# Attention scores issued six units ahead, behind the transposes of their slot, and the low part of W3 computed on VectorE

### What is the reference?

```python
x = _layernorm(x + _L0_attn_ref(x, ...))                  # linear attention, elu + 1 features
q, k, v = fp8_round(x) @ W_Q + b_Q, fp8_round(ctx) @ W_K + b_K, fp8_round(ctx) @ W_V + b_V
scores = jnp.einsum('bqhd,bkhd->bhqk', q, k) / 8.0
pattern = softmax(where(causal, scores, -1000.0))
x = _layernorm(x + einsum('bkhd,bhqk->bqhd', v, pattern) . W_O + b_O)
topv, topi = jax.lax.top_k(x @ Wg.T, 2); w = softmax(topv)
h = silu(x @ W1[e] + b1[e]) * (x @ W2[e] + b2[e])         # for the chosen experts e
x = _layernorm(x + sum over e of w[e] * (h @ W3[e] + b3[e]))
```

### Which lines change?

The scores are issued six units ahead (LOOK) where they were four ahead, and stand behind both transposes of the slot and the side jobs of its even unit. The probabilities, minima and sums get eight buffers (BUFS) where they had four, and GpSimd multiplies in place, so that the second buffer set is gone; the SBUF size is the same. The PSUM banks of the scores stay four. GpSimd's side jobs stand one or two units later. After the rounds the low part of W3 is computed on VectorE, ahead of its read of the gate logits; it was on GpSimd. ScalarE rounds one W3 part between its two reads of the transposed rows.

```diff
+LOOK = 6
+BUFS = 8
-        prob, pnorm = view(0, 4, SEQ), view(0, 4, SEQ)
+        prob = view(0, BUFS, SEQ)
@@ TensorE, run
-                    if u + 4 < UNITS or r.ahead:
-                        scores(r, u + 4)
                     transposes(r, u)
                     for job, k in r.slot(u):
                         product(r, job, k)
                     transposes(r, u + 1)
+                    if u + LOOK < UNITS or r.ahead:
+                        scores(r, u + LOOK)
                     if n == 0 and (p >= 1 or r.tail):
                         weighted(r, p - 1)
@@ ScalarE
-                wait_past(act, g_n, r.i, UNITS, u - 3)
+                wait_past(act, p_t, r.i, UNITS, u - BUFS + 1)
...
-                    if u + 4 < UNITS or r.ahead:
-                        exps(r, u + 4)
+                    if u + LOOK < UNITS or r.ahead:
+                        exps(r, u + LOOK)
...
-            for e in range(NE // 2, NE):
+                if (job, k) == ("x2T", 0):
+                    round_w3(NE // 2)
+            for e in range(NE // 2 + 1, NE):
                 round_w3(e)
@@ VectorE
-                    if u + 2 < UNITS or r.ahead:
-                        row_inv(r, u + 2)
+                    if u + LOOK - 2 < UNITS or r.ahead:
+                        row_inv(r, u + LOOK - 2)
...
-                    if u + 4 < UNITS or r.ahead:
-                        row_min(r, u + 4)
+                    if u + LOOK < UNITS or r.ahead:
+                        row_min(r, u + LOOK)
...
+            def w3_rest(e):
+                part = slice(e * FC * DIM, (e + 1) * FC * DIM)
+                ve.wait_ge(r_w3h, e + 1)
+                V.tensor_tensor(w3L[:, part], w3_raw[:, part], w3H[:, part].bitcast(F32), ALU.subtract).then_inc(r_w3l, 1)
...
             for _, job, k in r.table:
+                if job == "gate":
+                    for e in range(NE):
+                        w3_rest(e)
                 read(r, job, k)
@@ GpSimd
-                    G.tensor_scalar(pnorm[:, u % 4, 0:n], prob[:, u % 4, 0:n], sinv[:, u % 4:u % 4 + 1], 1.0,
-                                    ALU.mult, ALU.mult).then_inc(g_n, 1)
+                    b = u % BUFS
+                    G.tensor_scalar(prob[:, b, 0:n], prob[:, b, 0:n], sinv[:, b:b + 1], 1.0, ALU.mult, ALU.mult).then_inc(g_n, 1)
...
-            for e in range(NE):
-                part = slice(e * FC * DIM, (e + 1) * FC * DIM)
-                po.wait_ge(r_w3h, e + 1)
-                G.tensor_tensor(w3L[:, part], w3_raw[:, part], w3H[:, part].bitcast(F32), ALU.subtract).then_inc(r_w3l, 1)
```

More of the change, by code:

```diff
@@ L235, in decoder_kernel @@
         V_s = view(0, 2, TT, P)
-        prob, pnorm = view(0, 4, SEQ), view(0, 4, SEQ)
-        smin, ssum, sinv = view(0, 4), view(0, 4), view(0, 4)
+        prob = view(0, BUFS, SEQ)
+        smin, ssum, sinv = view(0, BUFS), view(0, BUFS), view(0, BUFS)
         PT = [view(0, TT, SEQ) for _ in range(4)]
         wO_raw = PT[0].rearrange("p a b -> p (a b)").rearrange("p (a b) -> p a b", b=DIM)
-        stage_w = [prob.rearrange("p a b -> p (a b)"), pnorm.rearrange("p a b -> p (a b)")]
+        stage_w = [prob[:, n * BUFS // 2:(n + 1) * BUFS // 2].rearrange("p a b -> p (a b)") for n in range(2)]
         w1_sb, w2_sb = view(1, NE * DC * FF), view(1, NE * DC * FF)
@@ L579, in transposes @@
                 for j in range(t + 1):
-                    last = nc.tensor.transpose(PS[:, 4 + e, j * P:(j + 1) * P], pnorm[:, u % 4, j * P:(j + 1) * P], ident)
+                    last = nc.tensor.transpose(PS[:, 4 + e, j * P:(j + 1) * P], prob[:, u % BUFS, j * P:(j + 1) * P], ident)
                 last.then_inc(p_t, 1)
@@ L621, in _ @@
                 product(prologue(), job, k)
-            for u in (0, 2):
+            for u in range(0, LOOK, 2):
                 scores(prologue(), UNITS + u)
@@ L745, in exps @@
                 n = (unit(u)[1] + 1) * P
-                wait_past(act, g_n, r.i, UNITS, u - 3)
+                wait_past(act, p_t, r.i, UNITS, u - BUFS + 1)
                 act.wait_ge(d_min, at(r.i, UNITS, u + 1))
-                A(prob[:, u % 4, 0:n], PS[:, u % 4, 0:n], ACT.Exp, bias=smin[:, u % 4:u % 4 + 1], scale=-1.0,
-                  accum_out=ssum[:, u % 4:u % 4 + 1]).then_inc(a_e, 1)
+                b = u % BUFS
+                A(prob[:, b, 0:n], PS[:, u % 4, 0:n], ACT.Exp, bias=smin[:, b:b + 1], scale=-1.0,
+                  accum_out=ssum[:, b:b + 1]).then_inc(a_e, 1)
             def z_rows(r, p):
@@ L784, in _ @@
                     k_exp_relu(prologue(), k)
-            for u in range(4):
+            for u in range(LOOK):
                 exps(prologue(), UNITS + u)
@@ L947, in row_min @@
                 ve.wait_ge(p_s, at(r.i, UNITS, u + 1))
-                V.tensor_reduce(smin[:, u % 4:u % 4 + 1], PS[:, u % 4, 0:n], AX_X, ALU.min).then_inc(d_min, 1)
+                V.tensor_reduce(smin[:, u % BUFS:u % BUFS + 1], PS[:, u % 4, 0:n], AX_X, ALU.min).then_inc(d_min, 1)
             def row_inv(r, u):
                 ve.wait_ge(a_e, at(r.i, UNITS, u + 1))
-                V.reciprocal(sinv[:, u % 4:u % 4 + 1], ssum[:, u % 4:u % 4 + 1]).then_inc(d_inv, 1)
+                V.reciprocal(sinv[:, u % BUFS:u % BUFS + 1], ssum[:, u % BUFS:u % BUFS + 1]).then_inc(d_inv, 1)
             def z_rest(r, p):
@@ L1055, in _ @@
                     V.tensor_scalar(wQ, wQ, -1.0 / HD ** 0.5, None, ALU.mult).then_inc(s_wscaled, 1)
-            for u in range(4):
+            for u in range(LOOK):
                 row_min(r, UNITS + u)
-            for u in range(2):
+            for u in range(LOOK - 2):
                 row_inv(r, UNITS + u)
@@ L1317, in run @@
                     wait_alone(po, d_inv, at(r.i, UNITS, u + 1))
-                    G.tensor_scalar(pnorm[:, u % 4, 0:n], prob[:, u % 4, 0:n], sinv[:, u % 4:u % 4 + 1], 1.0,
-                                    ALU.mult, ALU.mult).then_inc(g_n, 1)
-                    if r.tail and u == 12:
+                    b = u % BUFS
+                    G.tensor_scalar(prob[:, b, 0:n], prob[:, b, 0:n], sinv[:, b:b + 1], 1.0, ALU.mult, ALU.mult).then_inc(g_n, 1)
+                    if r.tail and u == 14:
                         out_rstd(r)
[L1322 to L1328, removed]
+                    if u in range(26, 30):
+                        x1_plus_bias(r, u - 26)
+                    if r.ahead and u in range(36, 40):
+                        x_plus_bias(r, u - 36)
+                    if r.ahead and u in range(40, 44):
+                        context_add(r, u - 40)
+                    if r.ahead and u == 45:
                         lin_rstd(r)
-                    if r.ahead and u in (50, 51):
-                        context_subtract(r, 2 * u - 100)
-                        context_subtract(r, 2 * u - 99)
+                    if r.ahead and u in (52, 53):
+                        context_subtract(r, 2 * u - 104)
+                        context_subtract(r, 2 * u - 103)
             for n in range(TT):
```

### Where does the old version spend its time?

One profiled execution on the slowest core, in us unless ns is written; L12 is line 12 of the kernel. 1 busy time (PEld: TensorE's weight loads), 2 busy tenths in 40 slices (PEclk: granted clock), 3 DMA queues, 4 the chain that ended last, 5 costly groups with the idle time before them and its releaser, 6 DMA issues.

```text
span 1612.0 us, 31156 instructions
## 1 busy us (share of the span) xinstructions
PE 1339.6 (83%) x8670; PEld 878.0 (54%) x8671; DVE 1067.5 (66%) x2702; ACT 672.7 (42%) x1803; POOL 630.7 (39%) x1028
## 2 busy tenths in 40 slices
PE   4589999899799799899889898832999999999920
PEld 2355665575576476576566565531566666665610
DVE  5767667567667667757756766568566666666647
ACT  1356555546545546636645656521111111111122
POOL 1134325324424424423523524344344444444445
PEclk9799999999999999999999999965999999999965
DMA  4200000000000000000000000533111111111156
GB/s 149 82 1 14 27 14 15 29 14 14 29 14 14 29 14 15 28 2 27 28 3 27 1 1 14 181 136 142 42 46 46 47 48 46 46 46 46 46 195 234
DMA packets 48990, 78.65 MB, mean 49 GB/s; under 512 B 6736, under 2 KB 29776, under 8 KB 48464
## 3 DMA queue, kind: packets, MB, share of 16 engines
q1 hardware_dynamic: 41936, 58.04, 10.7%
q0 software_dynamic: 6912, 18.88, 3.7%
HBM read 59.22 MB, written 17.69 MB: 48 GB/s over the span
## 4 chain that ended last, share of the span: by engine, by line
PE 67%; DVE 14%; issue 8%; ACT 3%; POOL 3%; DMA 3%; SPq 1%; DVEq 0%; POOLq 0%; ACTq 0%
PE PS L659 15%; PE PS L592 9%; PE PS L682 7%; PE PS L570 6%; PE PS L580 6%; PE PS L510 6%; PE PS L453 3%; PE PS L501 2%; PE PS L673 2%; PE PS L573 2%; PE PS L446 2%; PE PS L474 2%; DMA arena<-x_rows 2%; DVE w3H L956 2%; PE PS L488 2%
## 5 line engine op out<-in xcount | busy, mean ns | idle before, releaser
L1318 POOL TENSOR_SCALAR arena<-arena 128x512 f32<-128x512 f32 (+3 forms) x512 | 274.7, 541 | 495.7 <-DVE arena L952 491.8
L748 ACT ACTIVATE arena<-PS,arena 128x512 f32<-128x512 f32 (+3 forms) x512 | 269.4, 529 | 151.6 <-DVE arena L948 143.4
L948 DVE TENSOR_REDUCE arena<-PS 128x1 f32<-128x512 f32 (+3 forms) x512 | 243.2, 478 | 51.0 <-PE PS L573 50.9
L659 PE MATMUL PS<-arena 128*128 x572 | 270.8, 596 | 0.7 <-DVE arena L1186 0.7
L580 PE MATMUL PS<-cst,arena 128*128 128x128 f32 x1280 | 216.5, 283 | 39.1 <-POOL arena L1318 31.4
L570 PE MATMUL PS<-w3L 64*128 64x512 f32 (+3 forms) x1536 | 190.8, 354 | 18.1 <-issue 16.9
L767 ACT ACTIVATE arena<-PS 128x512 f32<-128x512 f32 (+3 forms) x256 | 112.3, 439 | 183.8 <-PE PS L580 182.2
L580 PEld LDWEIGHTS PS<-cst,arena 128*128 128x128 f32 x1280 | 145.2, 145 | 71.0 <-POOL arena L1318 43.4
L826 ACT ACTIVATE hTH<-PS 128x512 fp32r<-128x512 f32 x71 | 42.4, 597 | 323.7 <-PE PS L673 323.7
L570 PEld LDWEIGHTS PS<-w3L 64*128 64x128 f32 x1536 | 116.4, 188 | 79.9 <-issue 59.0
L592 PE MATMUL PS<-arena 128*64 128x512 f32 (+3 forms) x1024 | 156.9, 448 | 1.8 <-DVE w3L L866 1.1
(11 more groups left out here) (158 smaller groups left out, 2277.8 us busy)
## 6 DMA issues: line engine op xcount, KB each, us to landing
arena<-expert_rows SPq DMA_DIRECT2D x16, 512.0 KB, 4.1
arena<-in_xT SPq DMA_DIRECT2D x8, 512.0 KB, 3.6
arena<-in_cT SPq DMA_DIRECT2D x8, 512.0 KB, 4.8
arena<-in_x SPq DMA_DIRECT2D x8, 512.0 KB, 3.5
x_rows<-arena SPq DMA_DIRECT2D x8, 512.0 KB, 3.2
arena<-in_W3T SPq DMA_DIRECT2D x1, 4096.0 KB, 14.8
arena<-in_W1T SPq DMA_DIRECT2D x4, 1024.0 KB, 17.7
arena<-in_b SPq DMA_DIRECT2D x2, 2048.0 KB, 10.3
```

The source lines that it names most:

```text
L659: last = mm(PS[:, bank + h, :], xgT[:, h, k * P:(k + 1) * P], w_e[:, k * FF:(k + 1) * FF], start=k == 0, stop=k == DC - 1)
L748: A(prob[:, u % 4, 0:n], PS[:, u % 4, 0:n], ACT.Exp, bias=smin[:, u % 4:u % 4 + 1], scale=-1.0, accum_out=ssum[:, u % 4:u % 4 + 1]).then_i ...
L948: V.tensor_reduce(smin[:, u % 4:u % 4 + 1], PS[:, u % 4, 0:n], AX_X, ALU.min).then_inc(d_min, 1)
L1318: G.tensor_scalar(pnorm[:, u % 4, 0:n], prob[:, u % 4, 0:n], sinv[:, u % 4:u % 4 + 1], 1.0, ALU.mult, ALU.mult).then_inc(g_n, 1)
```

### What were the times without the change?

| what | value |
|---|---|
| median of 3 runs | 1621.2 us (1620.19 to 1624.54) |
| profiled execution, its time | 1613.79 us |
| its span in the profile | 1612.0 us |
| granted clock over the span | 0.935 |
| TensorE busy | 1339.6 us (83%) |
| VectorE busy | 1067.5 us (66%) |
| ScalarE busy | 672.7 us (42%) |
| GpSimd busy | 630.7 us (39%) |
| TensorE busy from 120 to 960 us, in the rounds | 760.4 of 840 us |
| TensorE busy from 1080 to 1130 us, routing | 10.2 of 50 us |

### What happened to the run time?

The kernel now needs 13.5% more time.

| what | before | after |
|---|---|---|
| median | 1622.1 us (4 runs, 1620.19 to 1624.54) | 1839.7 us (4 runs, 1837.77 to 1844.63) |
| ratio | | 1.1345, 95% interval 1.1316 to 1.1375 |
| span of the profiled execution | 1612.0 us | 1836.2 us |
| granted clock over the span | 0.935 | 0.888 |
| TensorE busy | 1339.6 us | 1443.4 us |

What follows compares the result with a forecast made beforehand. TensorE was taken to bound the rounds and VectorE the end behind them. From 1621.2 us, 9 us off behind the rounds and 3 us off in the rounds gave 1609 us, range 1582 to 1632 us.

Steps and rivals of the forecast that it cites:

- What bounds the rounds: In the attention rounds: TensorE bounds, busy 760 of 840 us.
- Looking six units ahead: In the rounds: GpSimd's rows get two more units, removing most of the transposes' wait, 27 us in eight rounds.
- a new round trip: In the rounds: bank 5's copy waits behind both minima; about 1 us at three places a round, 24 us in eight.
- The allowance that side jobs fill the gaps: In the rounds: of eight to ten gaps a round, side jobs and slack cover all but three.
- The strongest way to the other side: In the rounds: full microsecond at eight places every round, 64 us against 36 gained, 1649 us; no chance of its own.
- Behind the rounds, 9 us off: After the rounds: W3 subtractions moved from GpSimd to VectorE, norm and comparison faster, subtractions put back, sum 9 us off.
- The norm: Behind the rounds: VectorE's four norm instructions fall from 9.47 to 1.6 us with GpSimd idle, 7.8 us off.
- the comparisons: Behind the rounds: the comparison at L1103, 4.95 us beside GpSimd's subtractions, falls by about 4 us.
- the subtractions: Behind the rounds, before the gate logits: eight on VectorE, at most 9.8 us in 7.35 us, put 2 to 3 us back.

### Why was the prediction wrong?

The main cause of the measured outcome is the order of the programs in the attention rounds. TensorE issues the scores of the unit six ahead last in its slot, but VectorE and ScalarE, which work through their programs in order, take that unit's minimum and exponential in the same slot, ahead of VectorE's copy of the odd unit's transposes out of PSUM bank 5 and ahead of the next reads of side jobs (the projections and other products that stand between the units and go through banks 6 and 7). They stand still until the scores are there, the finished side jobs and transposes stay unread, and TensorE in turn waits for those reads. With the scores put back in front of the transposes, and all else as changed, the kernel took 1584.9 us instead of 1839.7. With TensorE's new order kept and only the readers (minimum, exponential and the reciprocal) put back to their old distance, four units ahead, it took 1604.6 us. In the changed kernel VectorE waited 266 us for the scores in an 840 us stretch where it had waited 46.

The Trainium skill (PSUM — Partial Sum Buffer, Engine vs sequencer instructions) says that the queues of ScalarE, VectorE and GpSimd are strictly first in, first out. By that rule a read behind a minimum can't pass it, and this case's timeline agrees: a side job finished at 572.96 us was read at 575.56 us, though ScalarE stood idle until 574.88 us: an exponential comes first in its program, and it waited for its minimum.

Point by point:

- What bounds the rounds: TensorE, busy 760 of 840 us. Right for the kernel before, and the reason why a stall of TensorE counts in full.
- Looking six units ahead takes away the transposes' wait for GpSimd's rows, worth 27 us. Right in mechanism: over the whole kernel that wait was 31.4 us before, 6.9 us in the changed kernel and 0.7 us with the scores put back in front. The kernel with the W3 part alone took 1611.9 us, with six units ahead, eight buffers and the scores in front 1584.9 us, 27 us less (26 us by the executions that the ratio uses). That the sizes agree so closely is in part luck: the 27 us came from 7.1 rounds in the stretch, which holds 6.75 (108 full-width minima, 16 a round), and the wait for the copy of bank 5 rose by 8 us in that kernel (6.8 to 14.4 us).
- The scores behind the transposes make a new round trip through both minima and the copy of bank 5, charged at 3 us a round, 24 us in all. This is the step that failed, in size and in reach. The mechanism was seen on one bank of one engine only. Even that wait was priced too low: TensorE's wait for the copy of bank 5 rose from 6.8 us (13 times) to 61.8 us (77 times) over the whole kernel, so 55 us at 64 more places, eight a round, where three were charged. Left out was that every read of a side job on VectorE and ScalarE stands behind the same minima and exponentials; both taken behind those reads brought the kernel from 1839.7 to 1675.8 us, 164 us. With the copy and the reads of K and Q also moved ahead of the minima the kernel fell to 1652.1 us, 24 us less, and a further 47.5 us went, to 1604.6 us, when the readers no longer asked for scores of their own slot at all. These steps were taken one on top of another, so each size holds only in this order.
- The allowance that side jobs fill the gaps had the wrong sign. A side job needs its bank read before the next one, so it adds a wait to the chain instead of hiding one: from 120 to 960 us TensorE waited 83 us for reads of side jobs where it had waited 21 us.
- TensorE's clock was in no term. In the stretch from 120 to 960 us it was granted 0.98 before and 0.90 after. The clock has two levels, 1.2 and 2.4 GHz. Cut into slices of 4 us, the stretch has 17 of 210 slices at a mean of 0.55 or less where it had 1. The Trainium skill (TensorE: Matmul & The Clock Gate, Part 1: The HAM clock gate) gives the lower level as that of an idle engine; the traces agree in that more time is spent at it where TensorE stands idle more. Of the 224 us of span, 120 are idle time of TensorE and 104 are a longer busy time for the same products. Most of the 104 us go with the clock: in the slices at 1.00 TensorE was busy 0.121 us per matmul instruction before and 0.126 us after, in the slices at 0.55 or less 0.21 us after. The difference at 1.00, some 22 us over the 4484 instructions of the stretch, is not explained by any run. With the readers four ahead the clock was 0.96 and TensorE busy 1345.2 us over the span. So clock and busy time come back with the stalls removed; the longer busy time nearly doubles the price of the idle time.
- The strongest way to the other side, 1649 us, priced the round trip at a full microsecond in eight places of every round, 64 us. For that wait it was nearly right (55 us at eight more places a round), but it priced no other and fell 191 us short.
- Behind the rounds, 9 us off: right in mechanism and nearly in size, 11.1 us in the traces and 11 us with the W3 part alone. The norm gained 8.1 us, the comparisons 4.1 us and a conversion 0.6 us, and the subtractions put back 1.6 us, where 2 to 3 were charged.

### What carries over to other kernels?

When an instruction is moved within one engine's program, list what its readers' programs have ahead of and behind the reader, and check that all the programs name the shared work in the same order; a reader asked for early blocks everything behind it, whatever it belongs to. If the producer must be late, keep the readers a slot further back than the producer: that alone was worth 235 us here (1839.7 to 1604.6 us). Price a new chain by all the buffers that hang on the blocked engine, not by the one that comes to mind, and allow for the clock that TensorE may lose with the stalls (0.98 to 0.90 in the rounds here).

### What did the runs show of the hardware that was not expected?

While GpSimd subtracted parts of W3 (9.38 us for four), VectorE's norm instructions beside it took 9.47 us for four instead of 1.38, so each one lasted as long as one of GpSimd's. GpSimd's second four, with less beside them on VectorE, took 9.44 us, so no price on GpSimd's side shows. The Trainium skill (SBUF — State Buffer, SBUF: two separate sides) calls the port pair that the two engines share an exclusive lock that is held for a whole instruction; the trace agrees. All eight subtractions took 9.16 us on VectorE, one every 1.15 us, half of GpSimd's 2.35 us.

The second surprise is the size of the clock's part. The stalls were short: from 120 to 960 us no wait of TensorE for another engine was above 2.0 us, and the 47 for the copy of bank 5 took 0.8 us in the mean. They went together with a granted clock of 0.90 from 120 to 960 us, and TensorE's products took 104 us longer beside 120 us more of idle time.
